# Causal attention with experts: two halves of a key head share one score bank

**Trace summary.** The page is one execution under the profiler, slowest core; times in us unless marked ns, Lnnn a source line. Parts: engine busy times, 40 slices in busy tenths (PEclk is TensorE's granted clock), DMA queues, the critical chain, the costliest instruction groups (busy, mean ns, idle before and its releaser), DMA issues.

```text
span 903.9 us, 28619 instructions
## 1 busy us (share of the span) xinstructions
PE 781.6 (86%) x10932; PEld 447.7 (50%) x10932; DVE 642.6 (71%) x2477; ACT 548.9 (61%) x926; POOL 294.5 (33%) x302
## 2 busy tenths in 40 slices
PE   2488588988999989979999899999999999999992
PEld 1234244555555545545555555555555555555441
DVE  3888877877788777766678886756577666665743
ACT  0244545656666656656776666767677777777650
POOL 1300670037100627650220120776363320000675
PEclk9678889999999999999999999999999999999986
DMA  6600228544222424324332333443554443331232
GB/s 177 187 2 1 63 78 249 182 158 143 102 94 93 135 94 152 127 77 148 119 111 94 101 111 105 155 157 100 177 160 140 143 145 124 125 114 61 55 83 61
DMA packets 111589, 106.32 MB, mean 118 GB/s; under 512 B 13252, under 2 KB 86100, under 8 KB 111191
## 3 DMA queue, kind: packets, MB, share of 16 engines
q1 hardware_dynamic: 103256, 87.64, 29.2%
q0 software_dynamic: 8192, 16.79, 6.7%
HBM read 25.34 MB, written 33.04 MB: 65 GB/s over the span
## 4 chain that ended last, share of the span: by engine, by line
PE 43%; DVE 29%; POOL 12%; issue 9%; ACT 4%; DMA 2%; SPq 1%; POOLq 0%; DVEq 0%; ACTq 0%
PE pvbank L621 11%; POOL x_slots L829 7%; PE sbank L557 7%; PE sbank L566 6%; POOL yg L844 4%; ACT probs L741 3%; PE misc L495 3%; DVE hl L1200 2%; PE misc L534 2%; DVE pvs L1165 2%; PE misc L505 2%; DVE proj L1046 2%; PE ybank L656 2%; PE ybank L633 1%; DVE xhl L984 1%
## 5 line engine op out<-in xcount | busy, mean ns | idle before, releaser
L741 ACT ACTIVATE probs<-sbank 128x1024 f32<-128x1024 f32 x384 | 390.8, 1019 | 81.6 <-PE sbank L566 80.7
L621 PE MATMUL pvbank<-probs,vw 128*32 128x128 f32 x6144 | 255.2, 285 | 5.4 <-ACT probs L741 3.2
L844 POOL DMA_INDIRECT yg<-y_slots,pos_i x128 | 123.2, 963 | 193.7 <-DMA y_slots<-y_sb 112.2
L621 PEld LDWEIGHTS pvbank<-probs,vw 128*32 128x32 f32 x6144 | 148.3, 111 | 68.0 <-issue 26.5
L751 ACT ACTIVATE y_sb<-ybank,y_scale 128x128 f32<-128x128 f32 x156 | 57.4, 368 | 176.5 <-PE ybank L661 173.6
L829 POOL DMA_INDIRECT x_slots<-xhl,pos_i x128 | 127.9, 1000 | 97.4 <-DVE pos_i L1031 59.9
L557 PE MATMUL sbank<-idb,negb 64*128 64x256 bf16 (+1 forms) x768 | 154.6, 322 | 5.3 <-issue 5.3
L566 PE MATMUL sbank<-qT,kpad 32*128 32x512 f16 x768 | 152.5, 394 | 0.0
L1200 DVE SCALAR_TENSOR_TENSOR hl<-hbank,hh 128x256 f16<-128x256 f32 x156 | 65.7, 421 | 109.7 <-ACT hh L756 106.9
L816 POOL TENSOR_TENSOR rstd<-vare,mhalf 128x2 f32<-128x2 f32 x32 | 22.5, 706 | 309.9 <-DVE vare L946 309.2
L746 ACT ACTIVATE xgT<-ybank 128x256 f16<-128x256 f16 x156 | 60.0, 384 | 48.8 <-PE ybank L633 43.0
(11 more groups left out here) (163 smaller groups left out, 1160.0 us busy)
## 6 DMA issues: line engine op xcount, KB each, us to landing
wst<-wpack SPq DMA_DIRECT2D x156, 288.0 KB
xg<-x_slots SPq DMA_DIRECT2D x156, 64.0 KB
y_slots<-y_sb SPq DMA_DIRECT2D x156, 64.0 KB
x_slots<-zeros_h SPq DMA_DIRECT2D x2, 3264.0 KB, 14.8
out_y<-partial SPq DMA_DIRECT2D x32, 128.0 KB
x_slots<-xhl,pos_i POOLq DMA_INDIRECT x128
yg<-y_slots,pos_i POOLq DMA_INDIRECT x128
x_slots<-zeros_h SPq DMA_DIRECT2D x1, 1984.0 KB, 11.3
```

What stands on the lines that cost most here:

```text
L621: last = pe.matmul(strip[:, P:S] if kb else every_other(strip, odd), vw[pair(b)][:, (kb * GF + gf) * 32:(kb * GF + gf + 1) * 32], probs[u ...
L741: nc.scalar.activation(dst[:], src[:], ACT.Exp).then_inc(probs_ready, 1)
L844: pool.indirect_dma_start(yg[n % YG][:, t, k, :], None, y_slots[g], bass.IndirectOffsetOnAxis(ap=pos_i[:, k, c:c + 1], axis=0))\
```

**Starting point.**

| what | value |
|---|---|
| median of three runs | 905.62 us (904.56 to 906.52) |
| profiled execution | 905.69 us, span 903.9 us |
| mean granted TensorE clock | 0.951 of full speed |
| TensorE busy | 781.6 us (86%) |
| VectorE busy | 642.6 us (71%) |
| ScalarE busy | 548.9 us (61%) |
| GpSimd busy | 294.5 us (33%) |
| chain that ended last | PE 43%, DVE 29%, POOL 12%, issue 9%, ACT 4%, DMA 2% |

**Computes.**

```python
xn = layernorm(x)                                  # 32 x 256 x 128
q, k = rotary(rms(xn @ Wq.T)) * gain, rotary(rms(xn @ Wk.T))
v = (xn @ Wv.T) * sigmoid(xn @ Wg_attn.T)
mask = tril(ones(256, 256))
a1 = softmax(where(mask, q1 @ k1.T / 2, min)) @ v1  # first half of a head
a2 = softmax(where(mask, q2 @ k2.T / 2, min)) @ v2  # second half
attn = concat([a1 - lam * a2, a1 + lam * a2]) @ Wo.T
probs = softmax(xn @ Wg); best two of 8 experts per token, weights to sum 1
ffn = sum over both of weight * (relu(xn @ W1[e] + b1[e]) @ W2[e] + b2[e])
out = x + attn + ffn
```

**Modification.** The quarters of diagonal blocks that the mask empties are no longer computed. Five kinds of units per pair of key heads take the place of twelve units a slot in all: two low units (the first 64 keys of a block of 128, both halves of the head, 64 partitions each, against the block's 128 queries), one high unit (the last 64 keys of both blocks against the last 64 queries of each), and two full units (the 128 early keys against the 128 late queries, one unit for each half). Since both halves of a head lie in one bank, one on the partitions of the other's tokens, the projection computes values and gates of the second half once more with the two groups of 64 tokens exchanged. Tiles are placed at half units, ten half units for three tiles, and the turns of the shared bank are laid out over ten units.

```diff
-UNIT = []
-for _f in range(2):
-    for _g in range(0, KVH, 2):
-        UNIT += [(_f, 0, ((_g, 0), (_g + 1, 1))), (_f, 0, ((_g + 1, 0), (_g, 1))), (_f, 1, ((_g, None), (_g + 1, None)))]
...
+LOW0, LOW1, HIGH, FULL0, FULL1 = range(5)
+UNIT = [(gp, kind) for gp in range(2) for kind in (LOW0, LOW1, HIGH, FULL0, FULL1)]
 assert len(UNIT) == UNITS
...
+TILE_HALF = 70
+X_HALF = {TILE_HALF + 10 * j // 3: j for j in range(TILES)}
+IN_HALF = {h + 2: j for h, j in X_HALF.items()}
+OUT_HALF = {h + 5: j for h, j in X_HALF.items()}
+assert max(OUT_HALF) < NB * HALVES
...
 def misc_steps(b, u):
 
-    rows = ROWS[b]
     turns = {0: ("pv_t", b - 1), 3: ("a_t", b - 1), 4: ("attn_out", b - 1)} if b > 0 else {}
-    for n, first in zip(rows, (1, 5)):
-        turns[first], turns[first + 1] = ("xn_t", n), ("proj", n)
+    for n, first, second in zip(ROWS[b], (1, 5), (2, 8)):
+        turns[first], turns[second] = ("xn_t", n), ("proj", n)
     if b < LAST:
-        turns[7], turns[8] = ("k_t", b + 1), ("q_t", b + 1)
+        turns[6], turns[7] = ("k_t", b + 1), ("q_t", b + 1)
     if b in COUNT_SLOT:
-        turns[10] = ("ranks", COUNT_SLOT.index(b))
+        turns[9] = ("ranks", COUNT_SLOT.index(b))
     return [turns[u]] if u in turns else []
...
+        def half_values(p, rows, high, f, c0, c1):
+
+            o = 16 + high * 256
+            return vw[p][rows, o:o + 256].rearrange("p (k g y) -> p k g y", k=T, g=KVH)[:, :, :, 8 * f + c0:8 * f + c1]
+
...
+        def half_window(p, high, kb, g):
+            o = 16 + high * 256 + kb * 128 + g * 32 - 16 * (g // 2)
+            return vw[p][:, o:o + 32]
+
+        def full_window(p, g, f):
+            o = 16 + 2 * 256 + 32 + g * 64 + f * 32 - 16 * (g // 2) - 8 * f
+            return vw[p][:, o:o + 32]
...
             def projection(b):
                 pe.wait_ge(misc_evacuated, TURN["proj", b] + 1)
                 for t in range(T):
-                    last = pe.matmul(misc[:, t * NPROJ:(t + 1) * NPROJ], xnT[:, t * P:(t + 1) * P],
-                                     wproj_sb[:], start=True, stop=True)
+                    pe.matmul(misc[:, t * PW:t * PW + NPROJ], xnT[:, t * P:(t + 1) * P], wproj_sb[:], start=True, stop=True)
+
+                turned = wproj_sb[:, D + KV:D + 3 * KV].rearrange("p (m f d) -> p m f d", f=2, d=HALF)[:, :, 1, :]
+                for t in range(T):
+                    for i in range(2):
+                        rows = slice(64 * i, 64 * i + 64)
+                        if t == 0:
+                            o = misc[rows, NPROJ:PW].rearrange("p (g s d) -> p s g d", s=2, d=HALF)
+                        else:
+                            o = misc[rows, PW + D + KV:PW + D + 3 * KV].rearrange("p (m f d) -> p m f d", f=2, d=HALF)[:, :, 1, :]
+                        last = pe.matmul(o, xnT[:, t * P + 64 * (1 - i):t * P + 64 * (1 - i) + 64], turned, start=True, stop=True)
                 last.then_inc(proj_psum, 1)
...
             def score_unit(b, u, general):
-                f, kb, parts = UNIT[u]
+                gp, kind = UNIT[u]
                 bank = sbank[u % 2]
-
-                for n, (g, odd) in enumerate(parts):
-                    o = bank[:, n * 512:(n + 1) * 512].rearrange("p (r q) -> p r q", q=P)
-                    rows = slice(0, P) if kb else slice(64 * odd, 64 * odd + 64)
-                    m = rows.stop - rows.start
-                    pe.matmul(o[:, :, 0:m], negb[rows, :], idb[rows, rows].unsqueeze(1).to_broadcast([m, REP, m]),
-                              start=True, stop=False, skip_group_check=True)
-                for n, (g, odd) in enumerate(parts):
-                    strip = slice(32 * g, 32 * g + 32)
-                    o = bank[:, n * 512:(n + 1) * 512]
-                    if kb:
-                        rhs = qT[pair(b)][strip, :, P:S]
-                    else:
-                        rhs = qT[pair(b)][strip].rearrange("p r (c o q) -> p r c o q", c=2, o=2)[:, :, :, odd, :]
-                    last = pe.matmul(o, kpad[pair(b)][strip, f, kb * P:(kb + 1) * P], rhs, start=False, stop=not general,
-                                     skip_group_check=True)
+                banks = [(n, 2 * n + gp, bank[:, n * 512:(n + 1) * 512]) for n in range(2)]
+
+                if kind in (LOW0, LOW1, HIGH):
+                    for n, g, o in banks:
+                        rows = slice(64 * n, 64 * n + 64)
+                        if kind == HIGH:
+                            pe.matmul(o, neg2[rows].rearrange("p a k -> p (a k)"),
+                                      idb[rows, rows].unsqueeze(1).to_broadcast([64, 2 * REP, 64]),
+                                      start=True, stop=False, skip_group_check=True)
+                        else:
+                            pe.matmul(o.rearrange("p (r q) -> p r q", q=P)[:, :, 0:64], neg2[rows].rearrange("p a k -> p (a k)"),
+                                      idb[rows, rows].unsqueeze(1).to_broadcast([64, REP, 64]),
+                                      start=True, stop=False, skip_group_check=True)
+                if kind == HIGH:
+                    for kb in range(T):
+                        for n, g, o in banks:
+                            strip = slice(32 * g, 32 * g + 32)
+                            last = pe.matmul(o.rearrange("p (r k q) -> p r k q", k=T, q=64)[:, :, kb, :],
+                                             kpad[pair(b)][strip, kb, 2:4, :].rearrange("p a k -> p (a k)"),
+                                             qT[pair(b)][strip, :, kb * P + 64:(kb + 1) * P],
+                                             start=False, stop=not general, skip_group_check=True)
+                else:
+                    kb = kind == LOW1
+                    for n, g, o in banks:
+                        strip = slice(32 * g, 32 * g + 32)
+                        if kind in (LOW0, LOW1):
+                            last = pe.matmul(o, kpad[pair(b)][strip, kb, 0:2, :].rearrange("p a k -> p (a k)"),
+                                             qT[pair(b)][strip, :, kb * P:(kb + 1) * P],
+                                             start=False, stop=not general, skip_group_check=True)
+                        elif kind == FULL1:
+                            last = pe.matmul(o, kpad[pair(b)][strip, 0, 1:3, :].rearrange("p a k -> p (a k)"), qT[pair(b)][strip, :, P:S],
+                                             start=True, stop=not general, skip_group_check=True)
+                        else:
+                            for i in range(2):
+                                last = pe.matmul(o[64 * i:64 * i + 64], kpad[pair(b)][strip, 0, 3 * i, :], qT[pair(b)][strip, :, P:S],
+                                                 start=True, stop=not general, skip_group_check=True)
...
             def values(b, u):
-
-
-                f, kb, parts = UNIT[u]
+                gp, kind = UNIT[u]
                 pe.wait_ge(probs_ready, at(b, UNITS, u + 3))
                 if u == 0:
-                    pe.wait_ge(v_ready, at(b, 2, 2))
+                    pe.wait_ge(v_ready, at(b, 5, 5))
                     pe.wait_ge(pv_evacuated, at(b, 1, 1))
-                for n, (g, odd) in enumerate(parts):
-                    gf = 2 * g + f
-                    for r in range(REP):
-                        strip = pvbank[32 * r:32 * r + 32, f, :]
-                        last = pe.matmul(strip[:, P:S] if kb else every_other(strip, odd),
-                                         vw[pair(b)][:, (kb * GF + gf) * 32:(kb * GF + gf + 1) * 32],
-                                         probs[u % RING][:, n * 512 + r * P:n * 512 + (r + 1) * P],
-                                         start=(u % (UNITS // 2) == 0 and n == 0),
-                                         stop=(n == 1 and u % (UNITS // 2) == UNITS // 2 - 1), skip_group_check=True)
+                ring = probs[(b * UNITS + u) % RING]
+
+                for n in range(2):
+                    g = 2 * n + gp
+                    if kind == HIGH:
+                        parts = [(half_window(pair(b), 1, kb, g), kb * P + 64, 64, 64 * kb) for kb in range(T)]
+                    elif kind in (FULL0, FULL1):
+                        parts = [(full_window(pair(b), g, kind - FULL0), P, P, 0)]
+                    else:
+                        kb = kind - LOW0
+                        parts = [(half_window(pair(b), 0, kb, g), kb * P, P, 0)]
+                    for window, q0, nq, c0 in parts:
+                        for r in range(REP):
+                            c = n * 512 + r * P + c0
+                            last = pe.matmul(pvbank[32 * r:32 * r + 32, gp, q0:q0 + nq], window, ring[:, c:c + nq],
+                                             start=(kind == LOW0 and n == 0), stop=(n == 1 and kind == FULL1),
+                                             skip_group_check=True)
                 last.then_inc(pv_done, 1)
...
                         if general:
                             exact_maxima(b + 1, b)
```

(101 more changed lines are left out.)

82 lines of the change are left out of this document (46 added, 36 removed).

**Predicted.** TensorE, busy 86% of the span, was taken to set the pace. 2.7 us a slot less 0.4 for the projection, net 2.3 over about 28 slots, gave 64 us; less 20 not arriving: 862 us, 835 to 886.

**Effect.** Change in run time: -4.3%.

The kernel takes 866.95 us (865.28 to 867.72) against 906.07 us beside it: ratio 0.9567, 95% interval 0.9546 to 0.9587. The profiled span falls from 903.9 to 865.5 us.

The account below looks back on a forecast made before the run.

Parts of the forecast that it names:

- Less TensorE work makes it faster: Whole kernel: TensorE sets the pace where the change acts, so less work there gives 862 us; faster 0.92.
- The saving in the units: Score and value units of each slot: 14.6 us fall to 11.9 us, so 2.7 us a slot go.
- The second projection: Extra projection in each slot: gives some 0.4 us back, leaving net 2.3 us over about 28 slots.
- What does not arrive: Slots preparing two later sequences: half the gain turns into waits for VectorE; with the end's gathers, 20 us taken off.
- The added VectorE work as a cause: VectorE gains about 0.8 us a slot of small multiplies and wider gates, in slots where half the gain is lost.
- The clock falls in new waits: TensorE's clock falls in the new waits, one part of the slower case of about 915 us; slower 0.06.
- the way to a slower kernel: Narrow matmuls cost by instruction, VectorE's longer turns hold the shared bank, TensorE's clock falls: about 915 us; slower 0.06.
- The end hangs on the gathers: Kernel's end: hangs on GpSimd's gathers, 4% of the chain, which do not shrink.

**Why the prediction was right, and which of its terms were not.**

The kernel became faster mainly because TensorE has less to do in each slot's score and value units, 10.8 us in place of 14.6. That this saving carries the gain is shown from both sides: the kernel before with its mask matmuls left out and nothing else changed, which takes the same 3.8 us off each slot, took 868.3 us, the changed kernel 866.95; and with 1.8 of the 3.8 us put back into the changed kernel as matmuls of zeros, 17 of the 39 us were lost again. That the first two times agree within 2 us is in part chance, as the gains fell on different slots. And the gain is 39 us, not some 110, because VectorE's queue and its turns with TensorE hold most slots: the changed kernel lost another 16 us when VectorE did one Newton step in place of three in the inverse roots for queries and keys, and 11.6 us when only the order of VectorE's work at a slot's end changed.

- **Less TensorE work makes it faster.** Right: 862 us was forecast, 866.95 measured, inside 835 to 886. Two terms missed, both by about 50 us, and that their errors cancelled is luck.
- **The saving in the units, put at 2.7 us a slot.** Mis-sized: 3.8 us. The values of a high unit were put at 0.87 us on average for twice the matmuls at half the width; they took 0.59, since 64 columns cost half of 128 (21.6 against 44.5 ns of busy time each). The scores of the split full unit took 0.48 us for 0.64, four matmuls largely side by side, and of the other 0.32 for 0.43. The net saving was also counted over 28 slots, and all 32 have these units: 110 us in place of 64.
- **The second projection, 0.4 us.** Right: 0.36 us.
- **What does not arrive, put at 20 us.** Mis-sized: about 70 of 110 us did not arrive. Where it was expected, it was lost, and far more of it than half: slots 2 to 10, which prepare two later sequences each but for slot 10 with one, gave 5.6 us of about 28 (9 x 3.8 less 17 projections of 0.36). VectorE works 22.5 of 26 us there, and the rest is mostly waits of its own for TensorE's turns. But slots that prepare nothing lost some as well: slots 22 to 26 went from 23.4 to 21.0 us, 2.4 of 3.8. There a cut of VectorE's Newton steps now gives 0.9 us a slot where it gave nothing before: these slots were TensorE's (busy 23.0 of 23.4 us), and the change let VectorE in.
- **The added VectorE work as a cause.** It was named as a part of the loss. Small: with most of it taken out the kernel took 864.4 us, 2.6 us less. VectorE's hold is older: one Newton step for three took the kernel before from 905.2 to 890.05 us, all of it in slots 0, 1 and 11 to 18, and the changed one to 850.7.
- **The clock falls in new waits.** It did (0.96 to 0.86 in slots 2 to 10), as a part of the way to a slower kernel, and it cost less than it took from TensorE. With matmuls filling TensorE's wait in slots 1 to 17, the clock of slots 2 to 10 rose to 0.93, and the kernel took 868.6 us, no less than without. That total is not the price of the clock alone. Slots 3, 7, 8 and 9, which went from 0.75, 0.94, 0.93 and 0.87 to 1.00, took 102.1 us in place of 106.9: of some 13 us that the lower clock took from TensorE there (busy time by what the clock lacked), 5 came back. Slots 5 and 10, where TensorE had waited 0.2 us at most for the copy, grew by 5.2 us under the filling. Of the 33 us that TensorE lost to the clock, 21 lie in slots 2 to 10 (219 x 0.14 - 229 x 0.04); if all of these slots are like those four, the larger part of the 21 was time in which TensorE would have waited for VectorE anyway, which is an estimate and not shown. For the slots from 18 on no run tried it. In one slot start the clock was 0.50 after a wait of 2.05 us, and rose again in a stretch that TensorE worked through. The Trainium skill, "TensorE: Matmul & The Clock Gate", Part 1, has the throttled clock as the default that activity releases; the trace agrees with that rise.
- **The end hangs on the gathers.** Right: 19.7 us behind the last copy of the value bank in both kernels, and the chain ends in GpSimd's gathers in both.

TensorE's largest wait is now for VectorE's copy of the value bank out of PSUM, 42.4 us where it was 13.3. The copy itself takes 0.68 us in both kernels; it comes late in VectorE's queue, and moving 1.75 us of statistics behind it took the kernel to 855.4 us. The Trainium skill, "TensorEngine Tiling (Array Packing)", Performance Considerations, says that tiling speeds up TensorE but not the emptying of PSUM, which may then set the pace. The trace agrees as far as that wait goes, though here the copy is late rather than slow.

What stays open: what ScalarE's shorter work (489.2 us for 548.9) and the order in ten units gave on their own. The changed kernel gained 10 us more in slots 11 to 31 than the kernel before without its masks, and 9 us less in the slots ahead of them, and no run took these parts apart.

**What to carry to other kernels.**

Size a saving on the busiest engine by the slots, not by the span: ask of each kind of slot which engine would be next and how far below it lies, since an engine that is busy 77% of the time, with waits for the other's turns inside its queue, was already a limit here. Such an engine can gain more from filling its own waits (1.75 us a slot moved: 11.6 us) than from dropping instructions beside the chain (24 us of VectorE time: 2.6 us; 38 us of Newton steps: 16 us). Before a low clock is blamed, fill the wait ahead of it with work that nobody needs, and see slot by slot whether the time follows, since the filling costs time of its own wherever there was no wait.

**What the runs showed that was not expected.**

- Value matmuls with 32-column weights cost by the column down to 64 columns: 32 of them took 0.59 us, 18 ns each from start to start, and 16 of 128 columns 0.58 us.
- A lower granted clock can be free or not, in neighbouring slots: 0.93 and 1.00 gave 25.9 and 25.8 us in slot 8, 0.87 and 1.00 gave 27.2 and 26.0 us in slot 9.
- Equal savings by two roads, masks left out in the old order or the new units, gave nearly equal times (868.3 and 866.95 us) with different waits: the old order lost less in slots 2 to 10 (247.3 against 253.9 us), the new one less in slots 22 to 26 (21.0 against 21.7 us each).
